# A two-layer attention block: three batches instead of four projected ahead of the scores, the other five spread over the first phases, one pair of operand stacks for both layers

### What is the reference?

```python
# layer 0: x is (8, 256, 128)
Q = _rope(heads(Wq)); K = _rope(heads(Wk)); V = heads(Wv)      # of _layernorm(x)
def attend(q, k):
    s = (q @ k.T + 0.1 * (q * q) @ (k * k).T) * inv_sqrt_d     # per head
    s = where(causal, s, -1e9)
    return softmax(s) @ V
out1 = attend(Q, K)
out2 = attend(_rotate_half(Q), _rotate_half(K))                # the same scores: both halves turned
x = x + (0.5 * (out1 + out2) + 0.05 * out1 * out2 * gate_w) @ Wo.T
x = x + relu(_layernorm(x) @ W1 + b1) @ W2 + b2
# layer 1: no rope, no squares, no causal mask
q, k, v = xn @ Wq + bq, xn @ Wk + bk, xn @ Wv + bv
x = x + softmax(q @ k.T * scale) @ v
x = x + (silu(_layernorm(x) @ wg.T) * (_layernorm(x) @ wu.T)) @ wd.T
```

### Which lines change?

- Three batches are projected ahead of the scores, not four. Batch 3 is normalised there but projected in slots -8 to -3, with its low parts in slot 1; batches 4 to 7 begin in slots -2, 6, 18 and 34 (before: -16, -13, -4 and 8).
- In the stretch ahead, the steps of queries and keys are interleaved (squares, high and low parts by half), and the load of the queries waits for the store of the queries alone.
- Both layers use the same two stacks. The clears of the second pair go; for the first two batches of layer 1 a transfer copies 24 zero rows of QS into KS, and those batches are loaded at the same place in the phases as the rest. The memset of ones for KS[1] moves from GpSimd to ScalarE.
- TensorE runs 20 matmuls on a cleared tile before the first transposes.

```diff
-EARLY = 4
+EARLY = 3
+WARM = 20
...
-STAGE_A = {4: dict(bn=-16, norm=-16, xT=-15, q=-13, k=-13, v=-10, rot_q=-12, rot_k=-11, sq_q=-11, sq_k=-10, hi=-9, lo=-7),
-           5: dict(bn=-13, norm=-12, xT=-8, q=-6, k=-4, v=-3, rot_q=-5, rot_k=-3, sq_q=-4, sq_k=-2, hi=-1, lo=1),
-           6: dict(bn=-4, norm=-3, xT=1, q=3, k=3, v=6, rot_q=4, rot_k=5, sq_q=5, sq_k=6, hi=7, lo=9),
-           7: dict(bn=8, norm=9, xT=17, q=19, k=22, v=28, rot_q=20, rot_k=23, sq_q=21, sq_k=24, hi=26, lo=28)}
+STAGE_A = {3: dict(bn=None, norm=None, xT=-8, q=-6, k=-5, v=-3, rot_q=-4, rot_k=-3, sq_q=-4, sq_k=-2, hi=-1, lo=1),
+           4: dict(bn=-2, norm=0, xT=3, q=5, k=6, v=7, rot_q=7, rot_k=8, sq_q=8, sq_k=10, hi=12, lo=14),
+           5: dict(bn=6, norm=10, xT=13, q=15, k=17, v=18, rot_q=18, rot_k=20, sq_q=19, sq_k=21, hi=22, lo=24),
+           6: dict(bn=18, norm=22, xT=27, q=28, k=29, v=30, rot_q=30, rot_k=32, sq_q=31, sq_k=33, hi=35, lo=37),
+           7: dict(bn=34, norm=39, xT=43, q=44, k=45, v=46, rot_q=46, rot_k=52, sq_q=47, sq_k=53, hi=55, lo=57)}
...
-LOADS = {(L, b): (L * B + b - 2, "mid") for L in range(2) for b in range(2, B)}
-LOADS.update({(1, 0): (4, "late"), (1, 1): (5, "late")})
+LOADS = {(L, b): (L * B + b - 2, "mid") for L in range(2) for b in range(B) if (L, b) > (0, 1)}
...
-                sp.wait_ge(s_scr[L][p], 32 * (b // 2 + 1))
+                if L == 1 and b < 2:
+                    n = (NS[0] - NS[1]) * HD * 3 // 2
+                    sp.dma_start(KS[p][R + h:R + h + n, cs], QS[p][MROW + 1:MROW + 1 + n, cs]).then_inc(s_st[L][p][c], 16)
...
+                sp.wait_ge(s_scr[L][p][0], 16 * (b // 2 + 1))
+                sp.dma_start(QS[p][0:R, cs], sq[:, cs]).then_inc(s_st[L][p][c], 16)
+                sp.dma_start(QS[p][R:R + h, cs], sq[0:h, cs]).then_inc(s_st[L][p][c], 16)
+                sp.wait_ge(s_scr[L][p][1], 16 * (b // 2 + 1))
+                sp.dma_start(KS[p][0:h, cs], sk[0:h, cs]).then_inc(s_st[L][p][c], 16)
+                sp.dma_start(KS[p][h:h + R, cs], sk[:, cs]).then_inc(s_st[L][p][c], 16)
...
-            for p in range(2):
-
-                pool.memset(KS[0][p][MROW:P].bitcast(U32), TWO_ONES).then_inc(s_ones[0], 1)
-                pool.wait_ge(s_ones[0], p + 1)
+            pool.memset(KS[0][MROW:P].bitcast(U32), TWO_ONES).then_inc(s_ones[0], 1)
+            pool.wait_ge(s_ones[0], 1)
...
-                    if i == -1 and s in (2, 6, 9, 12):
-
-                        n = (2, 6, 9, 12).index(s)
-                        cs = slice(HC * (n % 2), HC * (n % 2 + 1))
-                        clear(QS[1][n // 2][:, cs], s_init[1][n // 2])
-                    if i in (0, 1) and s in (6, 12):
-                        cs = slice(HC * (s // 12), HC * (s // 12 + 1))
-                        clear(KS[1][i][0:MROW, cs], s_init[1][i])
...
-            for n in range(2):
-                product(0, n)
+            product(0, 0)
             dve.wait_ge(s_x[2], 16)
             variance(0, 2)
+            product(0, 1)
+            low(0, 0)
+            product(1, 0)
+            low(0, 1)
             normalise(2)
-            for n in range(2):
-                product(1, n)
-            low(0)
+            product(1, 1)
             variance(0, 3)
-            normalise(3)
+            low(1, 0)
+            low(1, 1)
             for n in range(2):
                 product(2, n)
-            low(1)
             for n in range(2):
-                product(3, n)
-            low(2)
-            low(3)
+                low(2, n)
...
+            pe.wait_ge(s_warm, 1)
+            for _ in range(WARM):
+                pe.matmul(bank[7][:, 0:S], JUNK[:, 0, 0], JUNK[:, 1, 0:2].rearrange("q n k -> q (n k)"), start=True, stop=True)
             pe.wait_ge(s_id, 16)
```

More of the change, by code:

```diff
@@ L67 @@
 LAST_T = (3, 4, 0, 1)
-STAGE_A = {4: dict(bn=-16, norm=-16, xT=-15, q=-13, k=-13, v=-10, rot_q=-12, rot_k=-11, sq_q=-11, sq_k=-10, hi=-9, lo=-7),
-           5: dict(bn=-13, norm=-12, xT=-8, q=-6, k=-4, v=-3, rot_q=-5, rot_k=-3, sq_q=-4, sq_k=-2, hi=-1, lo=1),
-           6: dict(bn=-4, norm=-3, xT=1, q=3, k=3, v=6, rot_q=4, rot_k=5, sq_q=5, sq_k=6, hi=7, lo=9),
-           7: dict(bn=8, norm=9, xT=17, q=19, k=22, v=28, rot_q=20, rot_k=23, sq_q=21, sq_k=24, hi=26, lo=28)}
-A_BANK = {4: (6, 6, 7, 6), 5: (6, 6, 7, 6), 6: (6, 6, 7, 6), 7: (7, 7, 7, 6)}
-LOADS = {(L, b): (L * B + b - 2, "mid") for L in range(2) for b in range(2, B)}
-LOADS.update({(1, 0): (4, "late"), (1, 1): (5, "late")})
+STAGE_A = {3: dict(bn=None, norm=None, xT=-8, q=-6, k=-5, v=-3, rot_q=-4, rot_k=-3, sq_q=-4, sq_k=-2, hi=-1, lo=1),
[3 more added lines that the diff above has]
+           7: dict(bn=34, norm=39, xT=43, q=44, k=45, v=46, rot_q=46, rot_k=52, sq_q=47, sq_k=53, hi=55, lo=57)}
+A_BANK = {3: (6, 6, 7, 6), 4: (6, 6, 7, 6), 5: (6, 7, 6, 7), 6: (6, 6, 7, 6), 7: (6, 6, 7, 6)}
+LOADS = {(L, b): (L * B + b - 2, "mid") for L in range(2) for b in range(B) if (L, b) > (0, 1)}
 def phase(i):
@@ L176, in program @@
         NMN = sb("NMN", [P, 4, 2, TPB])
-        ZO = sb("ZO", [P, 2])
+        ZO = sb("ZO", [P, 3])
         STAT = sb("STAT", [P, 4, 2, TPB, 6])
@@ L194, in program @@
         VP = [sb(f"VP{p}", [P, TPB, H * 32]) for p in range(2)]
-        QS = [[sb(f"QS{L}{p}", [P, H, S], F16) for p in range(2)] for L in range(2)]
-        KS = [[sb(f"KS{L}{p}", [P, H, S], F16) for p in range(2)] for L in range(2)]
+        QS = [sb(f"QS{p}", [P, H, S], F16) for p in range(2)]
+        KS = [sb(f"KS{p}", [P, H, S], F16) for p in range(2)]
         PB = sb("PB", [P, RING, 2 * S])
@@ L222, in program @@
         s_out = sem("out_stored")
+        s_warm = sem("operand_cleared")
         s_fill = [sem(f"bank{k}_filled") for k in range(8)]
         s_free = [sem(f"bank{k}_emptied") for k in range(8)]
-        s_init = [[sem(f"stacks_cleared_{L}{p}") for p in range(2)] for L in range(2)]
-        s_ones = [sem("stack_ones_0"), sem("stack_ones_1")]
+        s_init = [sem(f"stacks_cleared_{p}") for p in range(2)]
+        s_ones = [sem(f"stack_ones_{p}") for p in range(2)]
         s_vz = sem("v_spread_cleared")
@@ L241, in program @@
         s_hi, s_lo = sem("hi_0"), sem("lo_0")
-        s_scr = [[sem(f"scratch_{L}{p}") for p in range(2)] for L in range(2)]
+        s_scr = [[[sem(f"scratch_{L}{p}{n}") for n in range(2)] for p in range(2)] for L in range(2)]
         s_hi1, s_lo1 = sem("hi_1"), sem("lo_1")
@@ L322, in load_stack @@
                 cs = slice(HC * c, HC * (c + 1))
-                if b < 2:
-                    sp.wait_ge(s_init[L][p], 4 if L else 2)
-                    sp.wait_ge(s_ones[L], p + 1)
-                else:
-                    sp.wait_ge(s_t, H * when(L, b - 2) + HC * (c + 1))
-                sp.wait_ge(s_scr[L][p], 32 * (b // 2 + 1))
+                if (L, b) < (0, 2):
+                    sp.wait_ge(s_init[p], 2)
+                    sp.wait_ge(s_ones[p], 1)
+                else:
+                    sp.wait_ge(s_t, H * (when(L, b) - 2) + HC * (c + 1))
+                if L == 1 and b < 2:
+                    n = (NS[0] - NS[1]) * HD * 3 // 2
+                    sp.dma_start(KS[p][R + h:R + h + n, cs], QS[p][MROW + 1:MROW + 1 + n, cs]).then_inc(s_st[L][p][c], 16)
                 sq, sk = [scr[L][b:b + 1, n].rearrange("o s (d h) t -> (o s d) h t", h=H) for n in range(2)]
-                for dst, src in ((QS[L][p][0:R, cs], sq[:, cs]), (QS[L][p][R:R + h, cs], sq[0:h, cs]),
-                                 (KS[L][p][0:h, cs], sk[0:h, cs]), (KS[L][p][h:h + R, cs], sk[:, cs])):
-                    sp.dma_start(dst, src).then_inc(s_st[L][p][c], 16)
+                sp.wait_ge(s_scr[L][p][0], 16 * (b // 2 + 1))
[4 more added lines that the diff above has]
+                sp.dma_start(KS[p][h:h + R, cs], sk[:, cs]).then_inc(s_st[L][p][c], 16)
             def store0(b):
@@ L338, in store0 @@
                     sp.dma_start(scr[0][b:b + 1, n].rearrange("o s f t -> f (o s) t"),
-                                 PR[b % 2][:, n]).then_inc(s_scr[0][b % 2], 16)
+                                 PR[b % 2][:, n]).then_inc(s_scr[0][b % 2][n], 16)
             def store1(b):
@@ L344, in store1 @@
                     sp.dma_start(scr[1][b:b + 1, n].rearrange("o s f t -> f (o s) t"),
-                                 PR1[b % 2][:, n]).then_inc(s_scr[1][b % 2], 16)
+                                 PR1[b % 2][:, n]).then_inc(s_scr[1][b % 2][n], 16)
             def load_max(i, c):
@@ L350, in load_max @@
                 sp.wait_ge(*emptied(f"mr{c}", i))
-                sp.dma_start(QS[L][b % 2][MROW:MROW + 1, HC * c:HC * (c + 1), :], MT[i % 2][c][:, :]).then_inc(s_mi[c], 16)
+                sp.dma_start(QS[b % 2][MROW:MROW + 1, HC * c:HC * (c + 1), :], MT[i % 2][c][:, :]).then_inc(s_mi[c], 16)
             def store_out(b):
@@ L451, in cut @@
                                    channel_multiplier=-1).then_inc(s_cut, 1)
-            for b in range(EARLY):
+            for b in range(2):
                 rstd(0, b)
-                if b >= 2:
```

(91 more changed lines are left out.)

### What does the profiler show before the change?

One profiled execution on the slowest core, in us unless ns is written; L12 is line 12 of the kernel. 1 busy time (PEld: TensorE's weight loads), 2 busy tenths in 40 slices (PEclk: granted clock), 3 DMA queues, 4 the chain that ended last, 5 costly groups with the idle time before them and its releaser, 6 DMA issues.

```text
span 345.0 us, 8370 instructions
## 1 busy us (share of the span) xinstructions
PE 297.0 (86%) x2832; PEld 214.5 (62%) x2832; DVE 254.5 (74%) x999; ACT 223.0 (65%) x501; POOL 164.8 (48%) x377
## 2 busy tenths in 40 slices
PE   1762778698898999999999999999999999998955
PEld 1641556465675767776767776677776666665633
DVE  5776569968768686767677767678988889895563
ACT  6254257867556585858586767678778767677621
POOL 7244348756558576777767744161404032230210
PEclk9986658999899999999999999999999999999997
DMA  6667322321311111414010101010211211100001
GB/s 198 236 150 163 114 64 62 99 57 48 108 49 49 46 50 48 124 49 123 2 34 0 33 26 47 10 56 24 60 48 39 60 44 29 38 4 18 8 9 30
DMA packets 23034, 21.19 MB, mean 61 GB/s; under 512 B 2896, under 2 KB 20048, under 8 KB 22992
## 3 DMA queue, kind: packets, MB, share of 16 engines
q1 hardware_dynamic: 22992, 20.66, 21.5%
HBM read 13.18 MB, written 7.34 MB: 59 GB/s over the span
## 4 chain that ended last, share of the span: by engine, by line
PE 65%; POOL 11%; DVE 11%; ACT 7%; issue 5%; POOLq 0%; ACTq 0%; DVEq 0%
PE bank L953 14%; PE bank L927 6%; PE bank L983 5%; PE bank L867 5%; PE bank L996 4%; PE bank L903 4%; PE bank L904 4%; PE bank L931 4%; POOL RS L411 3%; PE bank L1028 3%; POOL XN L418 3%; PE bank L1036 3%; PE bank L853 3%; PE bank L901 2%; ACT PB L569 2%
## 5 line engine op out<-in xcount | busy, mean ns | idle before, releaser
L569 ACT ACTIVATE PB<-bank 128x384 f32<-128x384 f32 (+1 forms) x256 | 133.8, 544 | 52.8 <-PE bank L929 30.0
L742 DVE TENSOR_REDUCE NM<-bank 128x2 f32<-128x512 f32 x128 | 83.7, 684 | 25.1 <-PE bank L904 24.9
L927 PE MATMUL bank<-QS,KS 128*128 128x256 f16 x256 | 70.2, 275 | 4.7 <-ACT PB L569 3.9
L953 PE MATMUL bank<-PB,VP 128*32 128x256 f32 (+1 forms) x1024 | 61.7, 358 | 2.1 <-POOL PB L450 1.2
L737 DVE CUSTOM_DVE_ANT_0 JUNK<-bank,MSF 128x128 bf16<-128x128 f32 x128 | 36.4, 285 | 33.2 <-PE bank L901 33.0
L739 DVE CUSTOM_DVE_ANT_0 JUNK<-bank,MSF 128x256 bf16<-128x256 f32 x128 | 53.7, 420 | 0.0
L953 PEld LDWEIGHTS bank<-PB,VP 128*32 128x32 f32 x1024 | 26.7, 109 | 25.1 <-issue 10.3
L450 POOL TENSOR_SCALAR_AFFINE_SELECT PB<-PB 128x512 f32<-128x512 f32 x64 | 40.8, 638 | 0.0
L853 PE MATMUL bank<-IDF,XN 128*128 128x128 f32 x64 | 14.2, 307 | 26.5 <-POOL XN L418 11.7
L901 PE MATMUL bank<-KS,QS 96*128 96x256 f16 x128 | 35.7, 284 | 0.0
L903 PE MATMUL bank<-KS,QS 96*128 96x256 f16 x128 | 35.2, 275 | 0.0
(11 more groups left out here) (92 smaller groups left out, 623.4 us busy)
## 6 DMA issues: line engine op xcount, KB each, us to landing
scr<-PR SPq DMA_DIRECT2D x16, 256.0 KB, 2.9
QS<-scr SPq DMA_DIRECT2D x16, 128.0 KB, 2.6
QS<-scr SPq DMA_DIRECT2D x32, 64.0 KB, 2.9
KS<-scr SPq DMA_DIRECT2D x32, 64.0 KB, 2.9
KS<-scr SPq DMA_DIRECT2D x16, 128.0 KB, 3.2
scr<-PR SPq DMA_DIRECT2D x16, 128.0 KB, 1.9
out_x<-xs SPq DMA_DIRECT2D x8, 128.0 KB, 1.8
W<-in_w SPq DMA_DIRECT2D x1, 576.0 KB, 5.8
```

Of the source, the lines that this page charges most:

```text
L569: act.activation(PB[:, s % RING, 0:n], scored(i, s)[:, 0:n], ACT.Exp).then_inc(s_e, 1)
L742: dve.tensor_reduce(m[:, s, 0:2], o[:, :].rearrange("q (n k) -> q n k", n=2), AX.X, ALU.max, negate=True).then_inc(s_mx, 1)
L927: pe.matmul(o[:, 0:S], k[:, 0:P], q[:, :], start=True, stop=True)
L953: ins = pe.matmul(o, v, pr, start=(g % 2 == 0 and kt == 0), stop=True, skip_group_check=True)
```

### How long did it take before?

| What | Value |
|---|---|
| Median of 3 runs | 345.02 us (344.98 to 346.15) |
| The profiled execution | 346.76 us, span 345.0 us |
| TensorE busy | 297.0 us (86%), granted clock 0.954 of full |
| VectorE busy | 254.5 us (74%) |
| ScalarE busy | 223.0 us (65%) |
| GpSimd busy | 164.8 us (48%) |
| Chain that ended last, by engine | PE 65%, POOL 11%, DVE 11%, ACT 7%, issue 5% |

### Faster or slower?

Run time went down by 4.0%.

The kernel after takes 332.94 us, median of 4 executions, against 345.58 us, 12.6 us less by the medians. One of the four took 1540.82 us at full granted clock; the ratio, 0.9598 (95% interval 0.9553 to 0.9643, 13.9 us less), leaves it out, and nothing here explains it. The three others took 330.08, 332.69 and 333.19 us.

The account below looks back on a forecast made before the run. TensorE was taken to bound the kernel from about 100 us on, so only an earlier phase 0 could gain: -17 us at the first shifted scores plus 6 given back, -11 us, for 334.5 us, range 329 to 341.

Parts of the forecast that it names:

- The bound: From about 100 us on TensorE, busy over nine tenths of the time, bounds the kernel; gain only from when phase 0 begins.
- its step that the shared stacks cost nothing: The shared stacks load like the others, half a phase ahead, at no cost.
- The stretch ahead: Before the first row maximum: faster first projection and earlier second store and stack free VectorE for maxima near 22 us, gaining 9.
- the term that was mis-sized: First maximum to first shifted scores: 15 us, not 23, with one projection there; first shifted scores near 37 us, 17 earlier.
- One of the forecast's reasons: ScalarE's clears, 4 us in phase -1 before, go away, which helps ScalarE there; no separate gain was given.
- What is given back: Phases 0 to 2 take batch 4 and most of batch 5 with little slack: 6 us lost in full.
- The sum: Whole kernel: 17 us gained by the earlier first shifted scores less 6 us given back, -11 us.
- The way to the other side: Half clock through phase -1 gains only 9 us; phases 0 to 2 each lose 4: 348 us; slower given 0.04.

### Why was the prediction right, and where it missed?

The main cause of the gain (345.6 to 332.9 us, 12.6 by the medians, ratio 0.9598): phase 0 starts 21.2 us earlier, the first shifted scores at 32.78 us instead of 53.98, and about 7 us of that are given back by phase 4. Two causes share the gain about equally. With the timetable of before put back into the new kernel, the time was 339.1 us and the first shifted scores came at 47.35 us: there TensorE stood 7.6 us (7.3 in the kernel before) ahead of batch 4's transpose, with ready scores behind it, and projected at half clock. With the new timetable alone in the kernel before it was 339.9 us, and phase -1, the stretch from the first row maximum to the first shifted scores, fell from 22.8 to 11.05 us at nearly the same granted clock (0.58 and 0.62): the wait and the work that went are the cause, not a change of the clock. The timetable is worth 6.2 to 6.4 us; the other parts together (interleaving with the split wait, shared stacks, warm matmuls) are worth the other 7.

Point by point:

- **The bound.** The forecast took TensorE as the bound from 100 us on and the gain as a shift of phase 0. From the transfer of phase 4's first maxima to the end pass 227.2 us (before 226.8), so this held, and so did its step that the shared stacks cost nothing, as far as one execution of each tells.
- **The stretch ahead.** Forecast: first projection 2 us, second store near 13 to 14 us, stack near 20 to 21, first maximum near 22, 9 us gained. Measured: 1.97 us, both stores issued from 12.04 to 13.7, first scores at 21.14, first maximum at 22.01, 9.2 gained. The warm start was worth little in it: without the warm matmuls the kernel took 333.2 us, since the load of the stack took up the delay of the first scores (21.24 and 21.14 us). The interleaving with the split wait was worth more: undone, 335.1 us.
- **Phase -1: the term that was mis-sized.** The forecast put the stretch from the first maximum to the first shifted scores at 15 us in place of 23; measured 10.8. So the first shifted scores moved by 21.2 us and not by 17. Only one projection stood in it, TensorE did not stand before a normalisation, and it was granted 0.72 of its clock from 22 to 34 us (before 0.62 from 27 to 54). One of the forecast's reasons did not show: with ScalarE's clears put back on spare tiles under the new timetable, phase -1 took 10.3 us and the first shifted scores came at 32.05 us. Under the old timetable they may have cost up to 1.6 us.
- **What is given back.** Forecast 6 us, as the volume of two batches at about 3 us each, in full; measured 6.8. That the size is so near is partly luck, for part of the mechanism was another. Up to the first maxima of phases 1 and 2 as many projections stand as before, and 1.4 and 0 us are given back; the 1.4 goes with a clock of 0.87 instead of 1.00 and was 0.2 us in another execution of the same instructions. The two extra projections (batches 6 and 7) stand in the next two stretches, which give back 3.9 and 1.5. Of the 3.9, 1.7 are no volume: GpSimd normalised batch 6 ahead of a cut (the causal mask on the exponentials) that TensorE waited for, and TensorE then ran at 0.50 and 0.66 of its clock for 4 us. With that normalisation one cut later the clock stayed at 1.00 there and the kernel took 330.8 us. That leaves 3.7 us as volume, in place of the 6 forecast. The kernel before had lost clock itself in the first of these stretches (0.91, 18.8 us; the old timetable in the new kernel took 17.3 at 1.00), and against that the volume is 5.2.
- **The sum.** -17 + 6 was forecast and -21.2 + 6.8 measured; the second miss takes back 0.8 of the 4.2 us of the first, and 332.94 lies in the range of 329 to 341. The way to the other side, a phase -1 at half clock and 12 us lost later, did not come.

What stays open: of the 7 us of the parts other than the plan, undoing the split wait with the interleaving returned 2.1, the warm matmuls 0.3 and the clears 1.4 with overlapping intervals. About 3 us are not put down to any part alone; the parts may cover for each other when one is undone at a time. The earlier place of layer 1's first two loads, which comes with the shared stacks, was never undone alone.

The Trainium skill, TensorE: Matmul & The Clock Gate, in Part 1 on the clock gate, says that the clock is granted at one of two levels, 1.2 or 2.4 GHz, according to how busy the engine has been. The traces agree: 0.50 behind the 7.6 us wait, and eight projection matmuls of 3.63 us there against 1.97 to 2.00 at full clock. The Trainium skill, Perfetto Trace Analysis, section Tensor Engine Instruction, says that GpSimd takes its work strictly in order; the trace agrees, with the cut at 62.91 us behind the 1.48 us normalisation.

### What carries over to other kernels?

Work may be put "early" in an in-order list and still make everything late: ask what stands behind each instruction of a start-up stretch and whether its input is there. Moving projections from an emptier stretch into fuller phases gained 6 us here, because in the emptier one they held up ready scores: TensorE stood 7.3 us. To price a schedule, follow a mark that recurs in each phase and subtract: it separates what the start gained from what later phases gave back, which the end time alone hides.

### What did the runs show of the hardware?

- One kernel's executions spread with the mean granted clock: the kernel with the spare clears took 330.92 us at 0.973, 333.45 at 0.964 and 335.73 at 0.959; the kernel before 343.45 at 0.965 and 346.68 at 0.954, but also 345.35 at 0.965, so the clock does not tell all of it. Differences of 2 us between two single profiles are within this.
- The clock row reads 1.00 in the first 12 us of before, while the eight projection matmuls there take 3.75 us, as they do again from 36.20 us at a row of about 0.50. At the start of a span the matmuls' own durations tell the level, not the row.
- The same instructions at the same place can run at either level. Behind the 20 warm matmuls the first projection took 1.97 us in the kernel after and 3.48 us with the old timetable put back; the third projection took 2.00 us in the kernel after and 3.68 us with batch 6 normalised later, though nothing differs between those two up to there. A warm start is no sure thing.
- The same pair of normalisations on GpSimd took 1.48 us at 61.31 us, while VectorE made low parts, and 0.88 us at 69.41. That the overlap is the cause was not tested.
